# Inverse square roots as one pow on GpSimd, and the leaky rectifier as one ScalarE activation

## What was changed

Every root becomes one `pow` with exponent -0.5 on GpSimd. VectorE writes the squares (with the small constant) to `rs_in` and signals; GpSimd waits in its own list for the root's number, computes, and signals back; VectorE does its other work in between and waits. Two GpSimd operations that split weights before the experts stand at other places of its list. The rectifier becomes one activation with a slope, and VectorE's maximum goes away.

```diff
+ROOTS = ([("x", 0), ("x", 1), ("pos", 0), ("pos", 1), ("null", 0), ("y", 0), ("x", 2), ("k", 2), ("q", 2, 0), ("q", 2, 1),
+          ("y", 1), ("x", 3), ("k", 3), ("q", 3, 0), ("q", 3, 1), ("y", 2), ("y", 3), ("x", 4), ("x", 5), ("y", 4)]
+         + [("tail", n) for n in range(3)])
...
-                nc.scalar.activation(act[c % 2], gate_ps[c % 2], ACT.Copy, scale=SLOPE).then_inc(act_ready, 1)
+                nc.scalar.activation(act[c % 2], gate_ps[c % 2], ACT.Prelu, alpha=SLOPE).then_inc(act_ready, 1)
...
+            def root(key):
+
+                result = root_of(key)
+                n = result.shape[-1]
+                pool.wait_ge(square_ready, nth_root(key))
+                nc.gpsimd.tensor_tensor(result, rs_in[:, 0:n], minus_half[:, 0:n], ALU.pow).then_inc(root_ready, 1)
+
             def unit(u):
+                if follows_late(u) and UNITS[u][0] == "L1":
+                    root(("k", u))
+                    root(("q", u, 0))
+                    if u == MOE_AFTER - 1:
+                        for n in range(KC):
+                            split_early_low(n)
                 for t in range(TPG):
                     tile = u * TPG + t
-                    for half in range(2):
-                        shift(tile, half)
+                    if t == 2 and before(u) is not None:
+                        root(("y", u - 1))
+                    shift(tile, 0)
+                    if t == 0 and UNITS[u][0] == "L1":
+                        root(("q", u, 1))
+                    shift(tile, 1)
+                    if tile == 1:
+                        root(("pos", 1))
+                    if tile == 3:
+                        root(("null", 0))
+                    if t == 2 and late(u):
+                        root(("x", u + 1))
                     for half in range(2):
                         normalise(tile, half)
...
             constants()
+            root(("x", 0))
             router_constants()
             sequence_rows()
             masks(("bk0", "bf1"))
-            chain("L0", range(MOE_AFTER))
-            chain("L3", range(MOE_AFTER, len(UNITS)))
+            root(("x", 1))
+            root(("pos", 0))
+            bias_of("L0")
+            null_logits(slice(0, H)).then_inc(bias_ready, 1)
+            for u in range(MOE_AFTER):
+                unit(u)
+            for n in range(KC, KC + 2):
+                split_early_low(n)
+            root(("y", MOE_AFTER - 1))
+            bias_of("L3")
+            root(("x", MOE_AFTER))
+            pool.wait_ge(down_done, NG * NCH)
+            masks(("bk0",))
+            null_logits(slice(0, H)).then_inc(bias_ready, 1)
+            root(("x", MOE_AFTER + 1))
+            for u in range(MOE_AFTER, len(UNITS)):
+                unit(u)
+            for n in range(len(TAIL)):
+                root(("tail", n))
...
-            def rsqrt(n, result, between=()):
-
-                v, r, s = rs_in[:, 0:n], rs_a[:, 0:n], rs_b[:, 0:n]
-                others = list(between)
-
-                def then(ins):
-                    own.add(ins)
-                    if others:
-                        others.pop(0)()
-                    own.wait()
-
-                then(ts(r.bitcast(I32), v.bitcast(I32), 1, None, ALU.logical_shift_right))
-                then(ts(s.bitcast(I32), r.bitcast(I32), -1.0, RSQRT_MAGIC, ALU.mult, ALU.add))
-                for step in range(3):
-                    then(tt(r, s, s, ALU.mult))
-                    then(stt(r, r, -0.5, v, ALU.mult, ALU.mult))
-                    then(stt(s if step < 2 else result, r, 1.5, s, ALU.add, ALU.mult))
-                for other in others:
-                    other()
+            def root(key, squares, least, op, between=()):
+
+                own.wait()
+                ts(rs_in[:, 0:squares.shape[-1]], squares, least, None, op).then_inc(square_ready, 1)
+                in_turn(between)
+                ve.wait_ge(root_ready, nth_root(key))
...
                 ve.wait_ge(act_ready, chunk + 1)
                 ve.wait_ge(up_done, chunk + 1)
-                linked(tt(act[c % 2], gate_ps[c % 2], act[c % 2], ALU.max))
                 ins = tt(hid[c % 2], act[c % 2], up_ps[c % 2], ALU.mult)
```

More of the change, by code:

```diff
@@ L37 @@
 TEMPERATURE = 8.0
-RSQRT_MAGIC = float(0x5F3759DF)
 F32 = mybir.dt.float32
@@ L122, in follows_late, with nth_root @@
     return before(u) is not None and late(u - 1)
+ROOTS = ([("x", 0), ("x", 1), ("pos", 0), ("pos", 1), ("null", 0), ("y", 0), ("x", 2), ("k", 2), ("q", 2, 0), ("q", 2, 1),
+          ("y", 1), ("x", 3), ("k", 3), ("q", 3, 0), ("q", 3, 1), ("y", 2), ("y", 3), ("x", 4), ("x", 5), ("y", 4)]
+         + [("tail", n) for n in range(3)])
+def nth_root(key):
+    return ROOTS.index(key) + 1
 FILL_TILE = TPG + 1
@@ L189, in program @@
         kscale = sb("kscale", [P, 1])
+        minus_half = sb("minus_half", [P, TPG * HALF])
         qT = sb("qT", [P, 2, NP, GW])
@@ L213, in program @@
         shift_x = sb("shift_x", [P, TPG])
-        rs_in = sb("rs_in", [P, TPG * H])
-        rs_a = sb("rs_a", [P, TPG * H])
-        rs_b = sb("rs_b", [P, TPG * H])
+        rs_in = sb("rs_in", [P, TPG * HALF])
         qr = sb("qr", [P, 2, TPG, HALF])
@@ L221, in program, with root_of @@
         krn = sb("krn", [P, TPG])
+        def root_of(key):
+            kind, n = key[:2]
+            if kind == "q":
+                return qr[:, key[2]].rearrange("p t h -> p (t h)")
+            if kind == "tail":
+                return rstd[:, TAIL[n].start:TAIL[n].stop]
+            return {"x": rstd[:, TPG:2 * TPG], "y": rstd[:, 0:TPG], "pos": rstd[:, 0:1], "null": krn[:, 0:1], "k": krn[:, :]}[kind]
         wtT = split("wtT", [P, KC, P])
@@ L366, in program @@
         link = sem("link")
+        square_ready = sem("square_ready")
+        root_ready = sem("root_ready")
         norm_ready = sem("norm_ready")
@@ L376, in program @@
         sq_used = sem("sq_used")
-        qss_read = sem("qss_read")
         v_ready = sem("v_ready")
@@ L704, in values @@
                 if b == 0 and tile + 1 in (2 * TPG, 3 * TPG):
-                    pe.wait_ge(qss_read, 2 * ((tile + 1) // TPG - NG + 1))
+                    pe.wait_ge(square_ready, nth_root(("q", (tile + 1) // TPG, 1)))
                 nc.tensor.matmul(pv_ps, vBD[:, u % 2, t, b].rearrange("p h d -> p (h d)"), prT[:, :, b * S:(b + 1) * S],
@@ L719, in out_projection @@
                     if tile + 2 in (2 * TPG, 3 * TPG):
-                        pe.wait_ge(qss_read, 2 * ((tile + 2) // TPG - NG) + 1)
+                        pe.wait_ge(square_ready, nth_root(("q", (tile + 2) // TPG, 0)))
                     if 0 < tile < LAST_TILE:
@@ L1296, in constants @@
                 nc.gpsimd.iota(pos_i.bitcast(I32), pattern=[[0, 1]], base=S - 1, channel_multiplier=-1).then_inc(const_ready, 1)
+                linked(nc.gpsimd.memset(minus_half[:, :], -0.5))
                 linked(nc.gpsimd.memset(pair_ones[:, :], 0.0))
@@ L1371, in unit, with bias_of @@
                         pool.wait_ge(bias_ready, 2)
-            def chain(name, units):
+            def bias_of(name):
                 bias_less_null(name)
@@ L1376, in chain @@
                     linked(bias_causal(name, half))
[L1377 to L1388, removed]
             def split_early_low(n):
@@ L1477, in pos_norm @@
                 linked(nc.vector.bn_aggr(mv[:, 0, :], stats[:, 0, :]))
-                linked(ts(rs_in[:, 0:1], mv[:, 0, 1:2], EPS, None, ALU.add))
-                rsqrt(1, rstd[:, 0:1], between)
-                own.wait()
+                root(("pos", n), mv[:, 0, 1:2], EPS, ALU.add, between)
                 linked(ts(h_pos, h_pos, mv[:, 0, 0:1], rstd[:, 0:1], ALU.subtract, ALU.mult))
@@ L1519, in null_key @@
                 linked(nc.vector.tensor_reduce(kss[:, 0:1], square, AX_X, ALU.add))
-                linked(ts(rs_in[:, 0:1], kss[:, 0:1], TINY_SQ, None, ALU.max))
-                rsqrt(1, krn[:, 0:1], between)
-                own.wait()
+                root(("null", 0), kss[:, 0:1], TINY_SQ, ALU.max, between)
                 linked(stt(w["ks"], w["ks"], TEMPERATURE, w["qs"], ALU.mult, ALU.mult))
@@ L1554, in norm_x @@
                     ve.wait_ge(xn_ready, u)
-                norms(TPG, TPG, between)
+                root(("x", u), mv[:, TPG:2 * TPG, 1], EPS, ALU.add, between)
                 stt(shift_x[:, :], mv[:, TPG:2 * TPG, 0], -1.0, rstd[:, TPG:2 * TPG], ALU.mult, ALU.mult).then_inc(norm_ready, 1)
@@ L1567, in normalised_x @@
                 last.then_inc(xn_shared, 1)
[L1569 to L1573, removed]
             def centred(u, t):
-                stt(y_sb[:, u % 2, t, :], y_of(u, t), mv[:, t, 0:1], W[UNITS[u][0]]["gout"], ALU.subtract, ALU.mult)
+                own.add(stt(y_sb[:, u % 2, t, :], y_of(u, t), mv[:, t, 0:1], W[UNITS[u][0]]["gout"], ALU.subtract, ALU.mult))
             def y_of(u, t):
@@ L1610, in finish_unit @@
                 y_stats(u, TPG - 1, TPG - 1, False)
```

(14 more changed lines are left out.)

## The program it belongs to

```python
def layernorm(x, g):                       # before and behind every attention
    mean = jnp.mean(x, axis=-1, keepdims=True)
    var = jnp.var(x, axis=-1, keepdims=True)
    return (x - mean) * jax.lax.rsqrt(var + EPS) * g

def l2norm(t):                             # keys and queries of the second attention
    n = jnp.maximum(jnp.linalg.norm(t, axis=-1, keepdims=True), 1e-12)
    return t / n

def _leaky(x):                             # LEAKY_SLOPE = 0.01
    return jnp.where(x >= 0, x, LEAKY_SLOPE * x)

gp = _leaky(jnp.einsum('th,ehm->etm', x, w_gate))
up = jnp.einsum('th,ehm->etm', x, w_up)
y_all = jnp.einsum('etm,emh->eth', gp * up, w_down)
y_sel = y_all[topk_idx, jnp.arange(T)[:, None], :]
y = (y_sel * topk_w[..., None]).sum(1).reshape(b, s, h)
p = _leaky(hidden_states @ sw_gate) * (hidden_states @ sw_up) @ sw_down

x = x + L0(x); x = x + L1(x); x = x + L2_experts(x); x = x + L3(x)
```

## Where the time went without the edit

| | |
|---|---|
| three runs | 473.05, 512.33 (median), 534.16 us |
| profiled execution | 472.17 us |
| its span | 470.4 us (cores 466.7 to 470.4) |
| TensorE busy | 448.1 us (95%) |
| VectorE busy | 343.0 us (73%), 859 instructions |
| ScalarE busy | 214.5 us (46%) |
| GpSimd busy | 139.0 us (30%) |
| GpSimd, 128 x 520 subtraction | 48 times, 1076 ns each |
| VectorE, 128 x 8 maximum from 128 x 520 | 48 times, 694 ns each |
| chain that ended last | PE 75%, DVE 14%, ACT 3%, issue 3%, DMA 2%, POOL 1% |

### Profiler output for the unedited kernel

The page is one execution under the profiler, slowest core; times in us unless marked ns, Lnnn a source line. Parts: engine busy times, 40 slices in busy tenths (PEclk is TensorE's granted clock), DMA queues, the critical chain, the costliest instruction groups (busy, mean ns, idle before and its releaser), DMA issues.

```text
span 470.4 us, 7391 instructions; the slowest of 8 cores (466.7 to 470.4 us)
## 1 busy us (share of the span) xinstructions
PE 448.1 (95%) x2646; PEld 335.0 (71%) x2646; DVE 343.0 (73%) x859; ACT 214.5 (46%) x384; POOL 139.0 (30%) x188
## 2 busy tenths in 40 slices
PE   5889999999999999999999899999999999999994
PEld 5667767676588665787767578887889776776663
DVE  6567677879746799857999797878866354457865
ACT  1647453643654433863544224322433664544340
POOL 8205434433400523503446000300000034354330
PEclk9789999999998999998999999999999999999998
DMA  7952100620000008300000007300000000000010
GB/s 176 136 106 68 47 1 1 64 85 0 1 1 1 0 1 234 103 1 0 2 0 1 0 1 154 95 0 1 1 1 0 1 0 1 2 1 1 15 54 23
DMA packets 24792, 16.27 MB, mean 35 GB/s; under 512 B 10908, under 2 KB 23988, under 8 KB 24756
## 3 DMA queue, kind: packets, MB, share of 16 engines
q1 hardware_dynamic: 24756, 15.81, 15.0%
HBM read 14.74 MB, written 1.06 MB: 34 GB/s over the span
## 4 chain that ended last, share of the span: by engine, by line
PE 75%; DVE 14%; issue 3%; ACT 3%; SPq 3%; DMA 2%; POOL 1%; DVEq 0%; ACTq 0%; POOLq 0%
PE y_ps L724 13%; PE pair_ps L646 8%; PE scores_ps L680 7%; PE proj_ps L646 7%; PE pair_ps L706 7%; PE prT_ps L851 6%; PE scores_ps L851 5%; PE prT_ps L691 4%; PE pair_ps L880 4%; PE y_ps L880 3%; PE scores_ps L675 2%; DMA X<-in_x 2%; DVE sc L1686 2%; PE pair_ps L660 1%; DVE den L1706 1%
## 5 line engine op out<-in xcount | busy, mean ns | idle before, releaser
L1346 POOL TENSOR_TENSOR sc<-sc,mx 128x520 f32<-128x520 f32 x48 | 51.7, 1076 | 139.5 <-DVE mx L1696 139.5
L724 PE MATMUL y_ps<-wo_late,oT 128*128 128x256 f32 x240 | 55.7, 384 | 0.3 <-ACT oT L1070 0.3
L706 PE MATMUL pair_ps<-prT,vBD 128*128 128x512 f32 x96 | 51.4, 617 | 2.7 <-ACT oT L1070 2.7
L680 PE MATMUL scores_ps<-kBD,qT 128*64 128x128 f32 x768 | 52.8, 280 | 0.0
L1355 POOL TENSOR_TENSOR pr<-sc,rc 128x512 f32<-128x512 f32 x48 | 51.4, 1070 | 0.0
L724 PEld LDWEIGHTS y_ps<-wo_late,oT 128*128 128x128 f32 x240 | 45.0, 193 | 7.5 <-issue 1.4
L680 PEld LDWEIGHTS scores_ps<-kBD,qT 128*64 128x64 f32 x768 | 41.0, 137 | 10.9 <-issue 10.9
L1706 DVE TENSOR_REDUCE den<-sc 128x8 f32<-128x520 f32 x48 | 32.9, 686 | 18.0 <-ACT sc L1083 17.6
L1088 ACT ACTIVATE prT<-prT_ps 128x512 f32<-128x512 f32 x48 | 27.9, 591 | 23.8 <-PE prT_ps L691 23.8
L1083 ACT ACTIVATE sc<-sc 128x520 f32<-128x520 f32 x48 | 30.2, 634 | 17.8 <-POOL sc L1346 17.4
L1696 DVE TENSOR_REDUCE mx<-sc 128x8 f32<-128x520 f32 x48 | 33.3, 694 | 3.3
(11 more groups left out here) (328 smaller groups left out, 997.4 us busy)
## 6 DMA issues: line engine op xcount, KB each, us to landing
wq_landing<-in_L_cond_Wq SPq DMA_DIRECT2D x3, 1024.0 KB, 7.0
X<-in_x SPq DMA_DIRECT2D x4, 256.0 KB, 5.7
wo_early<-in_L_cond_Wo SPq DMA_DIRECT2D x1, 1024.0 KB, 9.9
wo_late<-in_L_cond_Wout SPq DMA_DIRECT2D x1, 1024.0 KB, 9.3
wo_early<-in_L_cond_w_down SPq DMA_DIRECT2D x1, 1024.0 KB, 8.0
wq_landing<-in_L_cond_w_gate SPq DMA_DIRECT2D x2, 512.0 KB, 9.8
qT<-in_L_cond_w_up SPq DMA_DIRECT2D x2, 512.0 KB, 7.9
wo_late<-in_L_cond_Wo SPq DMA_DIRECT2D x1, 1024.0 KB, 8.1
```

What stands on the lines that cost most here:

```text
L680: last = nc.tensor.matmul(scores_ps[b * S:(b + 1) * S, 2 * n:2 * n + 2, :].rearrange("p h j -> p (h j)"), qT[:, par, n, t * P + b * S:t * ...
L706: nc.tensor.matmul(pv_ps, vBD[:, u % 2, t, b].rearrange("p h d -> p (h d)"), prT[:, :, b * S:(b + 1) * S], start=True, stop=True).then_inc ...
L724: last = nc.tensor.matmul(y_bank(tile), oT[:, tile % 2, n, :], w["wo"][:, n, :], start=(n == 0), stop=(n == NP - 1))
L1346: nc.gpsimd.tensor_tensor(sc[:, heads, :], sc[:, heads, :], mx[:, heads].unsqueeze(2).to_broadcast([P, HALF, S + 1]), ALU.subtract).then_i ...
```

## Forecast, written ahead of the run

The prediction took TensorE to bound the kernel where the change acts. Gains at the tail (2.4 us), the way into the experts (1.5) and the joints (1) sum to 4.9 us from 473.05, giving 468.0 us, range 463.5 to 472.5.

## Timing with the edit

The kernel now needs 0.61% more time.

The changed kernel takes 477.49 us (median of 14 runs, 473.48 to 479.8) against 474.01 us; the ratio is 1.0061, with a 95% interval of 1.0031 to 1.0090. So by this ratio it is 0.6% slower, about 2.9 us; it was forecast to be 5 us faster. Two of the three times shown ahead of the prediction (512.33 and 534.16) were disturbed executions and are left out of this ratio, as single ones like them (491.08 and 515.11 us) are left out of those of the experiments. The kernel before otherwise took 470.6 to 475.7 us.

A forecast was written before the change was run, and what follows sets the result against it.

The forecast's parts named there:

- what VectorE loses is off TensorE's path: Attention and expert stretches: TensorE busy 20.00 of 20 us, so most VectorE savings (some 40 us roots, 14 us maxima) bring nothing.
- 0.6 us with the hand-overs: Tail: one pow with a hand-over each way, partly hidden under the 0.47 us centring, replaces 2.5 us, saving 1.9.
- eight roots at 1 us each: Slower case: pow takes 1 us or more; eight roots on VectorE's chain add 1 us each, ending near 480 us.
- table reloads for the slope: Slower case: the rectifier's activation with a slope causes table reloads, with the time ending past 483 us.
- 2.4 us from the tail: After the last output product: 0.5 us from statistics starting earlier, 1.9 us from a shorter root between rs_in and X.
- 1 us from the joints between units: Between units, where TensorE idles 1.34 us in 180 to 200 us and a like time before: 1 us back.
- 1.5 us from the way into the experts: TensorE waits 1.9 us for routing weights; VectorE arrives some 3 us earlier without the unit's root, so 1.5 us back.
- The slope costs what the copy did: Expert rectifier: an activation with a slope should cost what the scaled copy did; the 20 maxima removed are mostly off the path.

## Afterwards

### Why the prediction was wrong

**The main cause.** GpSimd works its list in order, and in the fourth unit (the second group of the attention with normalised queries) the change put four long operations in a row there: a pow over 32 numbers a row (5.43 us), two weight splits that had stood ahead of the unit (5.13 us together), a subtraction (1.06 us) and a second such pow (5.43 us). The second half of the heads could only be scaled behind all four. TensorE then waited 3.0 us (median of eight cores; 1.5 to 4.1) and lost about as much again at a lower clock, 0.78 on average in that tile instead of 1.00. The unit's first three tiles took 35.6 us instead of 29.7. It took both parts. With the splits alone moved ahead of the first pow, the stretch took 30.7 us; with the splits left late and the four query roots alone back on VectorE, 30.2 us; with both, 29.7 us, as before the change. What counts is when the second subtraction starts, counted from the first scores of the unit: at 9.6 us (before) it costs nothing, at 12.0 us (late splits, Newton steps) 0.5 us, at 12.6 us (wide pow, early splits) 1.0 us, at 15.0 us (both) 5.9 us. This start is the same on all eight cores of each kernel to 0.1 us.

**The step that failed: GpSimd's side of the move was put at nothing.** The prediction reasoned that what VectorE loses is off TensorE's path, added up what comes back, and gave GpSimd's own list in the attention units no term. Its only price for a root was 0.6 us with the hand-overs, for the one number a row at the tail; "1 us or more" stands only in the sentence on the other side. The trace after shows a price by the number of elements: 0.55 us for one a row, 1.01 for four, 5.43 for 32, so about 0.16 us for each and 0.4 fixed ((5.43 - 1.01) / 28 and the rest). An ordinary GpSimd subtraction handles 520 a row in 1.08 us, 2 ns each. The four query roots alone are 21.7 of GpSimd's 40 us of new work. The second missing term is the place of the two splits, 5.13 us that the diff moved in plain sight behind the first query root. Together they cost 5.9 us in the fourth unit, where the sum had none.

The Trainium skill, "GPSIMD Engine Reference", section 3.1, puts a `tensor_tensor` operation with two inputs at about 2.6 cycles an element. The subtraction's 2.1 ns is near that, 2.5 cycles at the 1.2 GHz that the same page gives, but pow costs some 75 times what the subtraction costs an element, so that figure is no guide to it. A root on VectorE costs 11 operations of 0.16 to 0.19 us each at widths from 1 to 32, about 2 us when nothing disturbs it: the pow wins at one to four numbers a row and loses at 32.

**The other side: eight roots at 1 us each, or table reloads for the slope.** The prediction gave slower only these two ways, ending near 480 us and past 483. The direction of the first was right, and that it lies near the measured 477.49 is luck, for its place was wrong. Not many roots lost a little; one spot lost nearly everything. Table reloads did not occur: one load before and after.

**2.4 us from the tail.** Right: 6.5 us from the last product to the end became 4.2. The timeline of the last tile after (core 2) shows the short root:

```profile
463.42 3.72 PE L742 MATMUL proj_ps<-wo_late,oT 128*128 128x256 f32 x16
...
467.18 0.43 DVE L1617 BATCH_NORM_STATS2 stats<-proj_ps 128x6 f32<-128x256 f32 x1 [1.00 <-PE proj_ps L742]
...
467.86 0.15 DVE L1481 TENSOR_SCALAR rs_in<-mv 128x1 f32<-128x1 f32 x1
...
468.10 0.55 POOL L1382 TENSOR_TENSOR rstd<-rs_in,minus_half 128x1 f32<-128x1 f32 x1 [2.50 <-DVE rs_in L1481]
468.75 0.48 DVE L1630 SCALAR_TENSOR_TENSOR X<-y_sb,rstd,X 128x256 f32<-128x256 f32 x1 [0.34 <-POOL rstd L1382]
```

The statistics follow the product directly, and from the end of `rs_in` (468.01) to X pass 0.74 us instead of 2.5.

**1 us from the joints between units.** The size came out, the place in part: the one ahead of the fourth unit went from 35.8 to 34.8, but the like one ahead of the third stayed at 36.4.

**1.5 us from the way into the experts, as VectorE arrives some 3 us earlier.** Wrong. TensorE's wait for the routing weights went only from 1.9 to 1.7 us, and the stretch ahead of the experts from 18.8 to 18.6. VectorE took up the router's product 1.0 us earlier than before, 14.3 us behind the last tile's scores instead of 15.3, and could not be earlier, since it now waited for that product. Then it met a weight split on GpSimd (core 2, after):

```profile
256.16 0.19 DVE L1810 TENSOR_TENSOR xn<-proj_ps,cond_logits 128x32 f32<-128x32 f32 x1 [0.99 <-PE proj_ps L837]
...
257.79 4.52 DVE L1602 SCALAR_TENSOR_TENSOR y_sb<-y_sb,mv,vectors_late 128x256 f32<-128x256 f32 x2
```

```profile
257.15 4.88 POOL L1430 TENSOR_TENSOR down_low<-wo_early,down_high 128x1024 fp32r<-128x1024 f32 x2 [3.06 <-PE prT_ps L709]
```

Two operations that take 0.48 us each when GpSimd is idle took 4.52 us together beside the split. The kernel before had met the same split and lost nearly as much, in two places:

```profile
251.94 2.23 DVE L1794 TENSOR_TENSOR xn<-xn 128x32 f32<-128x32 f32 x1
...
255.14 1.98 DVE L1577 SCALAR_TENSOR_TENSOR y_sb<-y_sb,mv,vectors_late 128x256 f32<-128x256 f32 x2
```

That is about 3.1 us lost before and 3.6 after. Of the head start of 1.0 us about 0.5 was left, and TensorE's wait shrank by less than 0.3.

**The slope costs what the copy did and is off the path.** Right. With the rectifier alone changed the kernel came to a ratio of 0.9974 with 1 inside the interval, although VectorE lost 20 operations of 0.69 us.

**What stays open.** From the first gate product to the fifth unit every kernel with pow roots takes 119.5 us and both kernels without take 118.9. The loss of 0.6 us is spread over the chunks of both groups (about 0.05 us each) and no wait accounts for it. With the slope alone it is absent, so it comes with the roots or with the new order of GpSimd's list; how was not tried. Why TensorE's clock fell after the longer waits of the fourth unit was not tried either.

### What to carry to other kernels

Before an operation is moved to another engine, its price has to be known at the width at which it will run: here 32 numbers a row cost ten times one. On an engine that works in order, what counts is the sum of everything between its last idle moment and the result that somebody waits for; lay the whole list of the stretch end to end, moved operations included, against the slack (here the second subtraction cost nothing at 9.6 us behind the first scores, and something from 12.0 on). And where another engine bounds the kernel, taking 60 us off a neighbour yields only what stands at the joints and the tail, here 3.3 us. For this kernel that means: small roots on GpSimd, the wide ones left on VectorE. The two kernels built so came to ratios of 0.9950 (0.9899 to 1.0001) and 0.9914 (0.9885 to 0.9944).

### What was not expected of the hardware

- A GpSimd pow of 128 x 32 takes 5.43 us in every one of its four uses (5.426 to 5.433 on core 2), and 128 x 1 takes 0.54 to 0.72.
- Beside a GpSimd split of two 128 x 1024 pieces, short VectorE operations stretch to the length of GpSimd's: two 128 x 256 operations took 4.52 us instead of 0.96, and a 128 x 32 step 1.40 us instead of 0.19.
- An idle stretch can be paid for twice. In the changed kernel seven cores waited 2.6 to 4.1 us in the second tile of the fourth unit and ran it at a mean granted clock of 0.77 or 0.78; one waited 1.5 us and kept 1.00. In the kernel before and in the three with GpSimd's list eased this tile ran at 1.00 on every core. On core 2 the next tile was at 1.00 again:

```profile
216.90:232.50 15.60, 11.46 (x64) 7.88 (x63) 11.09 (x19) 5.58 (x9) 9.18 (x10) 0.78 0.00 0
232.50:241.60 9.10, 9.10 (x64) 6.38 (x63) 7.58 (x15) 4.95 (x8) 5.43 (x7) 1.00 0.01 3
```
